# Two-layer transformer block on one core: longer scratch transfers in the plan, P.V placed behind a visit

### What does this kernel compute?

```python
# x: (2, 512, 512); 32 heads of 16; two layers, each attention + gated FFN on the same normalized x
xn = _layernorm(x)
x = x + attn0(xn) + ffn0(xn)      # k and v have 8 groups, shared by 4 heads; causal; ffn0 norms xn again
xn = _layernorm(x)
x = x + attn1(xn) + ffn1(xn)      # 32 k and v heads, biases; T as in layer 0

# attention
q, k, v = ...                     # projections, head by head
scores = einsum('bhqd,bhkd->bhqk', q, k)            # masked above the diagonal
out = softmax(scores / sqrt(16)) @ v                # then concatenated, @ Wo + bo
# ffn
y = (silu(xn @ Wg) * (xn @ Wu)) @ Wd                # widths 1792 and 1376
```

### What was edited?

Three things are changed, all in `plan()` and its constants, and one bound in the builder. (1) The plan counts 8.0 us from the issue of a write to the scratch until it has landed, and 8.0 us for a read, where it counted 2.0 and 4.0; it counts more time of the sync queue for issuing them (1.95 and 1.25 us for 1.25 and 0.85), and 2.5 us for every other transfer instead of 2.0. (2) P.V of unit u has no queue and no position of its own any more: it is placed directly behind visit 12 + 5u. (3) The transpose of its output is placed at 1.44 units instead of 1.36. A visit without jobs is added at the end, to carry the last P.V.

```diff
+TRANS_VISITS = SCORE_VISITS + LAG
+PV_LATER = 0
...
-SP_US = {"wload": 0.43, "losave": 0.4, "loback": 0.4, "qkout": 1.25, "qkin": 0.85, "kin": 0.85, "mout": 0.4, "min": 0.8,
+SP_US = {"wload": 0.43, "losave": 0.4, "loback": 0.4, "qkout": 1.95, "qkin": 1.25, "kin": 0.85, "mout": 0.4, "min": 0.8,
...
-TRANSFER = 2.0
+TRANSFER = 2.5
+QK_WRITE, QK_READ = 8.0, 8.0
...
-PV_AT = 1.25
-OTR_AT = 1.36
+OTR_AT = 1.44
...
-        end["qkout", n] = place("sp", max(lo, reuse), "qkout", n, kind, l, b) + TRANSFER
+        end["qkout", n] = place("sp", max(lo, reuse), "qkout", n, kind, l, b) + QK_WRITE
...
             end["qkin", n] = end[kind, octet] = place("sp", max(end["qkout", n], slot_free(octet)), "qkin", n, kind,
-                                                      l, b, octet) + 2 * TRANSFER
+                                                      l, b, octet) + QK_READ
...
-            end["k", octet] = place("sp", max(written, slot_free(octet)), "kin", octet) + 2 * TRANSFER
+            end["k", octet] = place("sp", max(written, slot_free(octet)), "kin", octet) + QK_READ
...
-        if v >= LAG:
+        if LAG <= v < TRANS_VISITS:
             u, i = divmod(v - LAG, VISITS)
             ready = max(ready, after("tbank", 0), after("tbank", 1), at("min", u),
                         p_freed(JOBS * u + 2 * i + 1) - 0.4)
+        if pv_of(v) is not None:
+            ready = max(ready, pv_ready(pv_of(v)) - PE_US["ST"])
         return ready
 
+    def pv_of(v):
+
+        u, i = divmod(v - LAG - VISITS - PV_LATER, VISITS)
+        return u if u >= 0 and i == 0 else None
+
     def visit(v):
 
         e = pe_step(visit_ready(v), "ST", v)
+        if pv_of(v) is not None:
+            pv(pv_of(v))
...
-                        lambda v=v: visit_ready(v), lambda v=v: visit(v)) for v in range(SCORE_VISITS + LAG)]
+                        lambda v=v: visit_ready(v), lambda v=v: visit(v)) 
+                       for v in range(TRANS_VISITS + 1 + PV_LATER)]
...
-        queues["PV"].append((where(u + 1, PV_AT), lambda u=u: pv_ready(u), lambda u=u: pv(u)))
```

More of the change, by code:

```diff
@@ L563, in plan @@
     starts = [starts[0]] + starts[2::2] + [starts[-1] + 10.0 * i for i in range(1, 4)]
-    queues = {"visit": [], "PV": [], "Mt": [], "O": [], "pinned": pinned}
+    queues = {"visit": [], "Mt": [], "O": [], "pinned": pinned}
     units = 4 * QUADS
```

### Where does the old version spend its time?

The page is one execution under the profiler, slowest core; times in us unless marked ns, Lnnn a source line. Parts: engine busy times, 40 slices in busy tenths (PEclk is TensorE's granted clock), DMA queues, the critical chain, the costliest instruction groups (busy, mean ns, idle before and its releaser), DMA issues.

```text
span 963.9 us, 16514 instructions
## 1 busy us (share of the span) xinstructions
PE 875.2 (91%) x5804; PEld 666.8 (69%) x5804; DVE 532.4 (55%) x1584; ACT 450.7 (47%) x812; POOL 407.3 (42%) x551
## 2 busy tenths in 40 slices
PE   7789898979899998998979989699998989899987
PEld 5657565648678766775768867577667887566777
DVE  7645557547638575643656546554465465345433
ACT  3414445346537454443555545344365454344633
POOL 3224443334444543343435545244443645244543
PEclk9989999979999999998989999899998999989989
DMA  5661343332433325244262633615544463622211
GB/s 189 175 174 49 99 119 74 85 94 69 134 94 80 94 59 136 67 124 130 68 165 58 162 99 104 154 56 144 122 125 119 123 154 92 172 68 67 78 57 44
DMA packets 57697, 103.12 MB, mean 107 GB/s; under 512 B 6152, under 2 KB 9224, under 8 KB 57608
## 3 DMA queue, kind: packets, MB, share of 16 engines
q1 hardware_dynamic: 57616, 102.07, 39.3%
HBM read 78.92 MB, written 23.07 MB: 106 GB/s over the span
## 4 chain that ended last, share of the span: by engine, by line
PE 62%; DMA 21%; DVE 5%; SPq 4%; issue 3%; ACT 3%; POOL 1%; POOLq 0%; ACTq 0%; DVEq 0%
PE g_ring L1259 29%; PE acc L1259 16%; DMA qk_scratch<-qk_parts 10%; DMA k_op<-qk_scratch 6%; PE g_ring L1422 6%; PE s_bank L1382 5%; PE t_bank L1402 3%; DMA w_raw<-weights_in 2%; SPq L888 2%; SPq L899 1%; DVE s_bank L1223 1%; DMA q_op<-qk_scratch 1%; PE g_ring L1432 1%; DVE qk_parts L1162 1%; POOL w_lo L968 1%
## 5 line engine op out<-in xcount | busy, mean ns | idle before, releaser
L968 POOL TENSOR_TENSOR w_lo<-w_raw,w_hi 128x512 fp32r<-128x512 f32 x204 | 264.6, 1299 | 234.8 <-ACT w_hi L1010 231.1
L1223 DVE CUSTOM_DVE_ANT_0 s_bank<-s_bank,causal 128x128 f32<-128x128 f32 (+3 forms) x512 | 236.7, 519 | 98.5 <-PE s_bank L1382 97.8
L990 POOL TENSOR_SCALAR_AFFINE_SELECT p<-p 128x256 f32<-128x256 f32 (+1 forms) x320 | 121.1, 380 | 306.5 <-ACT p L1003 299.4
L1259 PE MATMUL g_ring<-xt_hi,w_hi 128*128 128x512 f32 (+1 forms) x504 | 215.1, 427 | 7.8 <-DVE gate L1187 3.4
L1010 ACT ACTIVATE w_hi<-w_raw 128x512 fp32r<-128x512 f32 x204 | 127.9, 629 | 197.7 <-PE g_ring L1259 81.0
L1259 PE MATMUL g_ring<-xt_lo,w_hi 128*128 128x512 f32 (+1 forms) x504 | 202.2, 401 | 0.0
L1259 PE MATMUL g_ring<-xt_hi,w_lo 128*128 128x512 f32 (+1 forms) x504 | 201.4, 400 | 0.0
L1003 ACT ACTIVATE p<-t_bank 128x512 f32<-128x512 f32 x320 | 173.6, 595 | 49.7 <-PE t_bank L1402 44.8
L1382 PE MATMUL s_bank<-k_op,q_op 48*128 48x128 f32 (+3 forms) x512 | 85.7, 392 | 53.0 <-DMA k_op<-qk_scratch 31.4
L1259 PEld LDWEIGHTS g_ring<-xt_hi,w_hi 128*128 128x128 f32 (+1 forms) x504 | 97.2, 193 | 47.6 <-issue 14.6
L1259 PE MATMUL acc<-w_hi,h_hi 128*128 128x256 f32 (+1 forms) x400 | 122.9, 307 | 0.4 <-DVE h_lo L1202 0.4
(11 more groups left out here) (89 smaller groups left out, 1050.5 us busy)
## 6 DMA issues: line engine op xcount, KB each, us to landing
w_raw<-weights_in SPq DMA_DIRECT2D x204, 256.0 KB, 2.9
qk_scratch<-qk_parts SPq DMA_DIRECT2D x72, 256.0 KB
q_op<-qk_scratch SPq DMA_DIRECT2D x32, 384.0 KB, 6.2
k_op<-qk_scratch SPq DMA_DIRECT2D x16, 384.0 KB, 6.5
k_op<-k_scratch SPq DMA_DIRECT2D x16, 192.0 KB, 6.2
x<-x_in SPq DMA_DIRECT2D x8, 256.0 KB, 4.8
y_out<-x SPq DMA_DIRECT2D x8, 256.0 KB, 2.2
k_scratch<-qk_parts SPq DMA_DIRECT2D x6, 256.0 KB
```

The source lines that it names most:

```text
L968: pool.tensor_tensor(w_lo[:, c % SPLIT, :], w_raw[:, c % RAW, :], w_hi[:, c % SPLIT, :].bitcast(F32), ALU.subtract).then_inc(split_done, 1)
L990: pool.affine_select(out=view, in_=view, compare_op=ALU.is_ge, fill=0.0, base=0, pattern=[[0, n], [1, P]] if n == 2 else [[1, P]], channel ...
L1223: last = dve.tensor_tensor_reduce(out=bank[:, at:at + n], in0=bank[:, at:at + n], in1=causal[:, 512 - n:], scale=1.0, scalar=LOWEST, op0=A ...
L1259: ins = pe.matmul(dst, w[a], xa[c], start=first and i == 0, stop=last and i == 2, skip_group_check=skip)
```

### How fast was the old version?

| | before |
|---|---|
| time, median of 3 runs | 964.23 us (959.39 to 968.35) |
| time of the profiled execution | 966.0 us |
| its span in the trace | 963.9 us |
| mean granted TensorE clock | 0.954 |
| PE busy (TensorE matmuls) | 875.2 us, 91% |
| DVE busy (VectorE) | 532.4 us, 55% |
| ACT busy (ScalarE) | 450.7 us, 47% |
| POOL busy (GpSimd) | 407.3 us, 42% |
| DMA moved | 103.12 MB, mean 107 GB/s |

### What happened to the run time?

Faster: a run takes 5.5% less time than it did.

The kernel after takes 910.49 us (median of 4 runs, 908.52 to 914.83) against 964.35 us before: a ratio of 0.945, 95% interval 0.9391 to 0.9509, so 53.9 us less. The profiled execution took 914.83 us, 4.3 us above that median; its span is 912.7 us. The one before took 966.0 us, some 2 us above its median and 4.4 us above the 961.64 us that the kernel before took beside most of the experiments. So the traces compare single executions, and a few us of any difference between two of them can be their scatter.

What follows compares the result with a forecast made beforehand. TensorE, busy 875.2 of 963.9 us, was taken to bound the kernel; idle time and clock, 31.4 + 8.6 + 13.6 = 53.6 us, were cut to three fifths, 32 us, giving 932 us, 8 times in 10 between 912 and 955.

Steps and rivals of the forecast that it cites:

- main cause: Score matmuls, second layer: plan's 2 and 4 us for the scratch put scores before k; eight stalls, 31.4 us, to win.
- P.V's new place: P.V directly behind a visit of half-row jobs: own waits 4.1 us, exponentials and maxima run under it; counted as nothing.
- the discount on the waits: Off the 53.6 us: longer reads, first k, other waits opening, lower clock grant; three fifths, 32 us, stay.
- The clock's share: TensorE behind each of eight stalls: 6.8 us at granted clock 0.75, so 1.7 us lost each, 13.6 us in all.
- the first k: First layer: scores wait once, 8.6 us, for the first k; counted in the sum, but with little work to hide behind.
- The fear that a busier TensorE would be granted less: TensorE's clock: a busier engine may be granted less; one reason for the discount, with no size of its own.
- The full sum: Waits and clock without discount: 31.4 + 8.6 + 13.6 = 53.6 us.
- A side effect that was named: Sync queue: reads issued behind more weight loads, which no longer queue behind a read waiting for its write; no separate size.
- The strongest way to the other side: Tail: scores start later, last units end behind covering feed-forward work; stalls' gain lost plus some 10 us: 974 us; slower 0.07.

### Why was the prediction wrong in its size?

The prediction was 932 us, 912 to 955; measured were 910.49 us. The direction and the main cause were right, the size was not. The step that failed is a term put at nothing: P.V's new place (with the later transpose of its output), counted as 0, is worth about 13 us. A second step, the discount on the waits, was also too large, but by itself it would have left the time inside the range.

**Main cause, right.** The plan decides the order of TensorE's work from assumed times. It counted 2 us for a write to the scratch and 4 us for a read where the trace has 6.1 to 9.3 and 6.5 to 8.5 us, so the scores of each octet stood in TensorE's order before their k was there. With the assumed times set to 8 and 8 us and nothing else changed the kernel took 924.59 us instead of 961.64; with all the longer times and P.V in its old place 922.83 us. That is 39 of the 54 us. The waits of the scores for k fell from 40.0 us to 1.7 us in that kernel and to 0.7 us in the whole change, and no matmul was saved (5804 and 5803 instructions).

**The clock's share, right.** The prediction took 1.7 us of lost clock per stall, 13.6 us in eight, from the 6.8 us behind one stall at a granted clock of 0.75. The mechanism shows where seven of the eight stalls lie, in the second layer from 484.5 us to the last phase's context transposes at 923.3 us: the same 2763 recorded matmuls were busy for 406.2 us before, for 393.1 us with the longer times alone and for 392.3 us with the whole change, 1.9 to 2.0 us per stall. Over the whole kernel PE's busy time fell from 875.2 to 860.9 and 857.8 us, in one execution each. The granted clock from 420 to 850 us rose from 0.95 to 1.00. The page "TensorE: Matmul & The Clock Gate" of the Trainium skill, in its part on the clock gate, says that idleness takes the clock to half and activity gives it back; the traces agree, with means of 0.67 and 0.75, between the two levels, behind waits and 1.00 where PE ran through.

**The discount of two fifths, too large.** Of the 53.6 us that waits and clock offered, the prediction kept 32, since other waits would open and the first k had little to hide behind. With the longer times alone the kernel took 38.8 us less by the medians (44.6 us of span between the two profiled executions), so 15 us or less were lost, not 22. The eight stalls gave nearly all: from the start of the first phase's context transposes (261.7 us before, 261.5 with the longer times) to that of the last phase's, the kernel became 42.4 us shorter, where the stalls and their clock offered 45.0. There was ready work at each of them, and it was long enough. For the first k the discount was right, and more than right: its wait of 8.6 us vanished, but those first context transposes started only 0.2 us earlier. The time went back into other waits and into 3.1 us of longer busy time for the same matmuls. Over the whole kernel the small waits grew too (that of the scores for the last step of the row maxima from 4.7 to 8.1 us, that of one projection for its input from 1.8 to 5.0 us). The fear that a busier TensorE would be granted less did not come true: the mean granted clock rose from 0.954 to 0.980, and to 0.976 with the whole change.

**P.V's place counted as nothing, wrong.** This is the term that carried the time out of the range: with the longer times alone 922.83 us lie inside it. Taken as the ratio of the whole change (0.945) to that of the longer times with the old P.V (0.9587), it is worth about 13 us. The prediction looked only at P.V's own wait, 4.1 us. Yet P.V's place also moves what stands around it, on every engine's order. One piece of that was shown: in the old order a weight load stood behind a write of q that waited 7 us for its data, ScalarE waited 6.7 us for these weights with two exponentials behind it, and TensorE stood 3.8 us and then ran at a mean granted clock of 0.67 for 10 us. Moving two loads ahead of that write, and nothing else, took 6.5 us by the medians from the kernel with the longer times (922.83 to 916.31) and 5.9 us from the kernel before (961.10 to 955.24). By the ratios to the kernel before, measured beside each, it is 3.5 and 3.7 us; the first lies within the measurement, the second just outside. The page "Perfetto Trace Analysis" of the Trainium skill, in its section on the Tensor Engine instruction, calls ScalarE strictly first in, first out; the trace agrees, as the two exponentials started at 196.4 us, behind the conversion of the weights that started at 195.9 us.

The other 6 to 10 us are open. The traces put them ahead of the context transposes of the second phase, which start at 467.0 us with the whole change and at 475.1 us with the longer times, the old P.V and the loads moved; but these are single executions, and the one of the whole change ran 4.3 us above its median. P.V's own wait was 5.8 us in the latter and is 0.4 us with the whole change, while the output transpose's wait for ScalarE is 9.0 us for 3.3. No run took P.V's overlap with the exponentials apart from the new order of the rest, nor from the transpose's move to 1.44 units.

**The full sum would have hit by luck.** Without any discount the 53.6 us give 910.6 us, all but the measured time. But waits and clock brought only 39 of them; the rest is P.V's place, for which the sum had no term.

**P.V's place alone does nothing.** P.V in its new place with the old times in the plan took 959.75 us for 961.64, ratio 0.9982. In its profiled execution the context transposes of the second phase start 12.3 us earlier than before, but from there to those of the last phase, where the scores still wait for the k of the scratch (28.8 us in the whole kernel), it takes 5.4 us more, and its other runs lay up to 7 us above the profiled one. The parts of the change do not simply add.

**A side effect that was named, smaller than thought.** The prediction also held that reads placed later in the sync queue keep weight loads from queueing behind them. With the whole change but the reads early in that queue again the queue stood 83.7 us at unfinished writes (90.1 before, 20.4 after), and the kernel took 918.17 us: this is worth at most some 9 us. The rest comes with the orders of the engines and of the other transfers, which that run left alone; it did not take TensorE's order apart from theirs.

**The strongest way to the other side** was a tail that stands open because the scores start later. From the last phase's context transposes to the end the kernel takes 40.7 us for 40.6: the delay never reached the end, most likely because the stalls had delayed the same scores just as much.

### What carries over to other kernels?

When a static order is built from assumed times, compare each assumed transfer with the one in the trace, from issue to landing; one that is too short puts a stall into the order of the bounding engine although work is at hand, and the repair costs nothing. Count with each stall the slow matmuls behind it, and discount each wait by itself: here eight stalls with long runs of independent work next to them gave 42 of 45 us, and one early wait with little beside it gave almost nothing. A move that looks neutral by its own wait still reorders in-order queues: look for loads standing behind a write that waits for its data.

### What did the runs show of the hardware?

Three writes of 256 KB each to the scratch, issued together, took 6.1 to 9.3 us to land in the second layer of the kernel before, and a read of 768 KB in two parts 6.5 to 8.5 us; around the longest write and the read behind it the DMA engines moved 168 and 177 GB/s, weight loads included. The page "DMA: Bandwidth & Descriptors" of the Trainium skill, in its anatomy of one DMA on the GpSimd path, puts the fixed part at about 2.0 us and adds bytes over 436 GB/s; for 768 KB as one transfer an estimate from it is 3.8 us. These transfers go through the sync queue and share it with weight loads, and the measured ones are about twice as long.

In the kernel before, a hole whose longest stall was 3.8 us was followed by ten microseconds at a mean granted clock of 0.67: the 12 matmuls right behind the stall took 5.43 us instead of 2.98, so the clock added 2.45 us to a wait of 3.8.

In one trace a dip came without a long stall. With the longer times, the old P.V and the two loads moved, TensorE waited twice for 1.2 us, with six short matmuls between, and the granted clock was at its lower level (0.50 of full speed) from 202 to 208 us:

```profile
202.00:204.00 2.00, 1.75 (x9) 1.43 (x9) 1.63 (x6) 1.15 (x3) 0.93 (x2) 0.50 0.03 8
204.00:206.00 2.00, 2.00 (x11) 2.00 (x10) 1.96 (x4) 0.62 (x2) 1.14 (x2) 0.50 0.35 120
206.00:208.00 2.00, 2.00 (x14) 0.42 (x17) 0.69 (x1) 0.63 (x1) 0.00 (x0) 0.50 0.98 196
```
